# The gate's convolution moved among the own heads, the gate eight heads later, and a repeated half that starts three heads together

## The diff under test

- The convolution leaves the repeated half. Own heads 0 to 7 carry two chunks each, SiLU follows in four batches after heads 1, 3, 5 and 7; its scratch is the space of heads 14 and 15 in `att`.
- The gate of head h is computed with head h + 8, that of the last eight after all heads. Q is scaled and multiplied with the scan's result without the gate, and the gate is multiplied in later (`mgt`).
- The repeated half begins with heads 0, 1, 2 together: for each normalised pair of chunks two matmuls of each of six groups. Seven heads instead of five run on the first subtile before the second begins. Banks go round over three steps instead of two; the norm matmul of step i follows the K group of step i + 1, and uses the V bank. The own heads' Q norm follows the next head's K.
- The constants come as one DMA, after the first block of `xdup`, which is laid out in larger pieces; weights of four heads instead of two are held in `xcv`; six weight loads go ahead of the second block of `xdup` instead of two.

The core of the diff:

```diff
-HEAD0 = 5
+HEAD0 = 7
+HELD = 4
...
-STAT_AT = {0: [(1, h) for h in range(8)], 1: [(1, h) for h in range(8, 16)]}
-STAT_AT.update({5 + q: [(2, 4 * q + h) for h in range(4)] for q in range(4)})
-STAT_AT.update({9 + q: [(3, 4 * q + h) for h in range(4)] for q in range(4)})
-ROWS_AT = {2: 1, 9: 2, 13: 3}
...
-CONV_AT = {17 + h: [h] for h in range(14)}
-CONV_AT[31] = [14, 15]
-SILU_AT = {21: range(0, 4), 25: range(4, 8), 29: range(8, 12)}
+STAT_AT = {10 + q: [(2, 4 * q + h) for h in range(4)] for q in range(4)}
+STAT_AT.update({16 + q: [(3, 4 * q + h) for h in range(4)] for q in range(4)})
+ROWS_AT = {15: 2, 22: 3}
+APPLY_AT = {3: [(1, 2), (1, 3)], 4: [(1, 4), (1, 5)], 5: [(1, 6)], 6: [(1, 7)]}
...
+GLAG = 8
+SILU_AT = {1: range(0, 4), 3: range(4, 8), 5: range(8, 12), 7: range(12, 16)}
...
+        ctmp = att[:, 14 * NTOK:16 * NTOK].bitcast(F32)
...
+        MSEQ = []
+        for h in range(NCH):
+            MSEQ += [(k, h, s) for k in "kvq" for s in range(2)]
+            if h >= GLAG:
+                MSEQ += [("g", h - GLAG, s) for s in range(2)]
+        MSEQ += [("g", h, s) for h in range(NCH - GLAG, NCH) for s in range(2)]
+        MBANK = {g: n % 6 for n, g in enumerate(MSEQ)}
+        MFREE = {"k": "mkv", "v": "mvc", "q": "mqr", "g": "mg1"}
...
# TensorE, repeated half
+            def dbank(i, v):
+                return 2 * (i % 3) + v
+
+            def dnorm(i):
+                E.wait_ge(S["dsq"], i + 1)
+                E.wait_ge(S["dvc"], i + 1)
+                E.matmul(bank(dbank(i, 1)), ones1[:, :], half(sk, i % 2), start=True, stop=True).then_inc(S["dpn"], 1)
+
+            for p in range(8):
+                E.wait_ge(S["vap"], 2 * (p + 1))
+                for i in range(3):
+                    if p == 0:
+                        wait_w(E, LK[0, i])
+                    mm = part(dbank(i, 0), wbuf(LK[0, i]), lambda c: blk(c, 0), 2 * p, 2 * p + 2)
...
+                    mm = part(dbank(i, 1), wbuf(LV[0, i]), lambda c: blk(c, 0), 2 * p, 2 * p + 2)
...
+            def dgroup(i, v, p0, p1):
...
+                if p0 == 0:
+                    wait_w(E, ld)
+                    E.wait_ge(S["dln" if v else "dkv"], i - 2)
...
+                else:
+                    dgroup(i, 0, 0, 8)
+                    if i > 3:
+                        dnorm(i - 1)
+                    dgroup(i, 1, 0, 8)
                 for b, hh in STAT_AT.get(i, ()):
-                    if b == 1:
-                        E.wait_ge(S[f"xb{hh // 4}"], 16)
                     stat(b, hh)
...
# TensorE, own heads
                 for s in range(2):
+                    mgroup("k", h, s)
+                    if h:
+                        qnorm(h - 1, s)
+                    elif s == 0:
+                        dnorm(NSTEP - 1)
...
+                if h >= GLAG:
+                    if h == GLAG:
                         E.wait_ge(S["csilu"], NCH)
+                    for s in range(2):
+                        mgroup("g", h - GLAG, s)
+            for h in range(NCH - GLAG, NCH):
+                for s in range(2):
+                    mgroup("g", h, s)
...
# VectorE, own heads
             for h in range(NCH):
+                if h:
+                    main_q(h - 1)
...
+                    E.tensor_tensor(z, bank(MBANK["k", h, s]), half(sv, s), ALU.mult).then_inc(S["mkv"], 1)
+                    if s == 0 and 2 * h < NCH:
+                        conv(2 * h)
...
+                if 2 * h < NCH:
+                    conv(2 * h + 1)
+                if h >= GLAG:
+                    main_gate(h - GLAG)
+            main_q(NCH - 1)
+            for h in range(NCH - GLAG, NCH):
+                main_gate(h)
...
# ScalarE, repeated half
+            for i in range(3, NSTEP):
+                dup_sq(i)
+                if i > 3:
+                    dup_rn(i - 1)
+                stats = STAT_AT.get(i, ())
+                for b, hh in stats[:2]:
+                    main_cast(b, hh)
+                dup_v(i)
+                for b, hh in stats[2:]:
+                    main_cast(b, hh)
+                if i in ROWS_AT:
+                    ln1_rows(ROWS_AT[i])
...
# GpSimd and SyncE
-                if n == 2:
+                if n == 6:
                     for q in range(4):
...
-            wait_w(E, LV[0, 1])
+            E.wait_ge(S["xa3"], 16)
+            E.dma_start(out=cst_sb[:, :], in_=d_cst).then_inc(S["con"], 16)
+            E.dma_start(out=h128_sb[:, :], in_=d_h128).then_inc(S["coh"], 16)
+            wait_w(E, LV[0, 5])
```

More of the change, by code:

```diff
@@ L148, in build_nc @@
         S = {n: ent(nc.semaphore(n)) for n in SEMS.split()}
+        cw_sb = cst_sb[:, 0:NCH * KC]
+        cb_sb, gb2, lnwc, lnbc, gbc = [cst_sb[:, (KC + n) * NCH:(KC + n + 1) * NCH] for n in range(5)]
         epsc, onec, pnb, pne = cols[:, 0:1], cols[:, 1:2], cols[:, 2:3], cols[:, 3:4]
@@ L183, in bc2, with sqs @@
             return t.rearrange("p (o t) -> p o t", o=1).broadcast_to((128, 2, SUB))
-        def sqs(h):
-            return xcv[:, 8192 + h * SUB: 8192 + (h + 1) * SUB]
+        def sqs(b, h):
+            if b < 2:
+                return lnx[:, (NCH * b + h) * SUB:(NCH * b + h + 1) * SUB]
+            return xcv[:, h * SUB:(h + 1) * SUB]
         rcb = rc[:, :].bitcast(BF16)
@@ L302, in stat @@
                     E.wait_ge(S["asq"], (8 if b == 1 else 24) + h + 1)
-                E.matmul(bank(7), onesc[:, :], sqs(h), start=(h == 0), stop=(h == NCH - 1),
+                E.matmul(bank(7), onesc[:, :], sqs(b, h), start=(h == 0), stop=(h == NCH - 1),
                          skip_group_check=True).then_inc(S["pst"], 1)
@@ L309, in tensor @@
                 stat(0, h)
[L311 to L317, removed]
-                    for p in range(8):
-                        E.wait_ge(S["vap"], 2 * (8 * s + p + 1))
-                        mm = part(i % 2, wv, lambda c: blk(c, s), 2 * p, 2 * p + 2)
-                else:
[L322 to L331, removed]
+            def dbank(i, v):
+                return 2 * (i % 3) + v
@@ new lines, in dnorm @@
+            def dnorm(i):
[8 more added lines that the diff above has]
+                    mm = part(dbank(i, 0), wbuf(LK[0, i]), lambda c: blk(c, 0), 2 * p, 2 * p + 2)
+                    if p == 7:
+                        mm.then_inc(S["dk"], 1)
+                    if p == 0:
+                        wait_w(E, LV[0, i])
+                    mm = part(dbank(i, 1), wbuf(LV[0, i]), lambda c: blk(c, 0), 2 * p, 2 * p + 2)
+                    if p == 7:
+                        mm.then_inc(S["dv"], 1)
@@ new lines, in tensor @@
+            for hh in range(NCH):
+                E.wait_ge(S[f"xb{hh // 4}"], 16)
+                stat(1, hh)
+                if hh in (3, 7, 11):
+                    dnorm(hh // 4)
+            def dgroup(i, v, p0, p1):
+                h, s = DSTEPS[i]
+                ld = (LV if v else LK)[0, h]
+                if p0 == 0:
+                    wait_w(E, ld)
+                    E.wait_ge(S["dln" if v else "dkv"], i - 2)
+                mm = part(dbank(i, v), wbuf(ld), lambda c: blk(c, s), 2 * p0, 2 * p1)
+                if p1 == 8:
+                    mm.then_inc(S["dv" if v else "dk"], 1)
@@ new lines, in tensor @@
+            for i in range(3, NSTEP):
+                if i == HEAD0:
+                    for p in range(8):
+                        E.wait_ge(S["vap"], 2 * (8 + p + 1))
+                        for n in range(2):
+                            if p == 0 and n == 0:
+                                dgroup(i, 0, 0, 1)
+                                dnorm(i - 1)
+                                dgroup(i, 1, 0, 1)
+                            else:
+                                dgroup(i + n, 0, p, p + 1)
+                                dgroup(i + n, 1, p, p + 1)
+                elif i == HEAD0 + 1:
+                    dnorm(i - 1)
+                else:
+                    dgroup(i, 0, 0, 8)
+                    if i > 3:
+                        dnorm(i - 1)
+                    dgroup(i, 1, 0, 8)
@@ L332, in tensor, with mgroup @@
                 for b, hh in STAT_AT.get(i, ()):
-                    if b == 1:
-                        E.wait_ge(S[f"xb{hh // 4}"], 16)
                     stat(b, hh)
+            def mgroup(k, h, s):
+                n = MSEQ.index((k, h, s))
+                ld = {"k": LK.get((1, h)), "v": LV.get((1, h)), "q": LQ[h], "g": LG[h]}[k]
+                if s == 0:
+                    wait_w(E, ld)
+                if n < 6:
+                    E.wait_ge(S["dkv" if n % 2 == 0 else "dln"], [30, 30, 31, 31, 29, 29][n] + 1)
+                else:
+                    kk, hh, ss = MSEQ[n - 6]
+                    E.wait_ge(S[MFREE[kk]], 2 * hh + ss + 1)
+                if k == "g":
+                    mm = group(n % 6, wbuf(ld), lambda c: tok(xcv, c, s))
+                else:
+                    mm = group(n % 6, wbuf(ld), lambda c: lnk(c, s))
+                mm.then_inc(S["m" + k], 1)
@@ L337, in tensor, with qnorm @@
```

(255 more changed lines are left out.)

148 lines of the change are left out of this document (35 added, 113 removed).

## The program it belongs to

```python
x_conv = silu(causal_conv4(x) + conv_b)             # depthwise, 4 taps along t
q, k, v = x @ Wq.T, x @ Wk.T, x @ Wv.T              # 16 heads of 128
gate = sigmoid(x_conv @ gate_w.T + gate_b)
q, k = l2norm(q), l2norm(k)
S_t = gamma[h] * S_{t-1} + k_t * v_t                # scan along t
y = layernorm((gate * S * q) @ Wo.T)
x = x + y
# then x = x + fwht(silu(n @ W1.T) * (n @ W3.T)) @ W2.T, n = layernorm(x)
```

## The kernel as it stood

| | us |
|---|---|
| time, 3 runs | 2343.43, 2445.98, 2723.25 (median 2445.98) |
| profiled execution, its own time | 2343.87 |
| its span, slowest core (all cores 2338.5 to 2342.3) | 2342.3 |
| TensorE busy | 2240.7 (96%) |
| VectorE busy | 946.5 (40%) |
| ScalarE busy | 596.3 (25%) |
| mean granted TensorE clock, cores | 0.984 to 0.986 |

### One profiled run, no edit

How to read it: one execution, slowest core, us unless ns; L and a number is a source line. 1 busy time by engine, 2 the same in 40 slices (tenths; PEclk the granted TensorE clock), 3 DMA queues, 4 the chain that set the end, 5 groups by cost and what they waited for, 6 DMA issues and landing times.

```text
span 2342.3 us, 27795 instructions; the slowest of 8 cores (2338.5 to 2342.3 us)
## 1 busy us (share of the span) xinstructions
PE 2240.7 (96%) x10208; PEld 1000.2 (43%) x10208; DVE 946.5 (40%) x1442; ACT 596.3 (25%) x880; POOL 181.8 (8%) x344
## 2 busy tenths in 40 slices
PE   3899989999999999899999999999999989999999
PEld 1343434444444443334444444444444434444444
DVE  4778863333333225740324112411331275444443
ACT  2463655445444434421111111111111100000000
POOL 1000000000000100011000000000000000000000
PEclk7999989999999999999999999999999989999999
DMA  9633434444444563699544444444444436565652
GB/s 152 174 55 57 70 61 74 73 72 75 78 73 73 92 107 64 99 216 185 93 72 73 75 77 73 73 73 77 76 72 73 76 59 126 118 117 108 116 109 63
DMA packets 64083, 213.71 MB, mean 91 GB/s; under 512 B 7120, under 2 KB 11216, under 8 KB 63952
## 3 DMA queue, kind: packets, MB, share of 16 engines
q0 software_dynamic: 52032, 178.28, 47.2%
q1 hardware_dynamic: 11920, 33.66, 4.0%
HBM read 373.40 MB, written 16.78 MB: 167 GB/s over the span
## 4 chain that ended last, share of the span: by engine, by line
PE 84%; DVE 9%; issue 2%; DMA 2%; ACT 2%; DVEq 0%; SPq 0%; ACTq 0%; POOLq 0%
PE ps L279 62%; PE ps L494 18%; DVE rc L545 2%; DMA wring<-w 2%; PE ps L446 1%; DVE att L548 1%; DVE xcv L548 1%; DVE sc L605 1%; DVE lnx L548 0%; PE ps L303 0%; DMA h_sb<-h 0%; PE ps L296 0%; ACT xcv L806 0%; DVE rc L573 0%; DVE sc L598 0%
## 5 line engine op out<-in xcount | busy, mean ns | idle before, releaser
L279 PE MATMUL ps<-xcv,wring 128*128 128x512 bf16 x4608 | 1015.6, 380 | 13.9 <-DMA wring<-w 7.0
L279 PEld LDWEIGHTS ps<-xcv,wring 128*128 128x128 bf16 x4608 | 450.1, 98 | 561.9 <-issue 23.5
L279 PE MATMUL ps<-lnx,wring 128*128 128x512 bf16 x1536 | 341.8, 381 | 3.6 <-DVE sc L598 3.6
L279 PE MATMUL ps<-att,wring 128*128 128x512 bf16 x1152 | 269.3, 390 | 26.9 <-DVE att L548 25.6
L678 DVE TENSOR_TENSOR rd<-sc,ps 128x1024 bf16<-128x1024 bf16 x54 | 65.9, 1221 | 561.9 <-PE ps L279 561.9
L494 PE MATMUL ps<-x_sb,wring 128*128 128x512 bf16 x1024 | 234.0, 382 | 3.6 <-DVE x_sb L721 3.6
L279 PEld LDWEIGHTS ps<-lnx,wring 128*128 128x128 bf16 x1536 | 150.9, 98 | 186.9 <-issue 7.4
L954 ACT ACTIVATE sc<-ps 128x1024 bf16<-128x1024 f32 x54 | 55.3, 1024 | 662.6 <-PE ps L279 662.6
L997 POOL DMA_DIRECT2D wring<-w x212 | 112.0, 528 | 1276.2 <-PE ps L279 878.7
L279 PEld LDWEIGHTS ps<-att,wring 128*128 128x128 bf16 x1152 | 113.5, 100 | 174.4 <-issue 48.2
L494 PEld LDWEIGHTS ps<-x_sb,wring 128*128 128x128 bf16 x1024 | 100.8, 99 | 126.8 <-issue 7.9
(11 more groups left out here) (151 smaller groups left out, 1728.6 us busy)
## 6 DMA issues: line engine op xcount, KB each, us to landing
wring<-w POOLq DMA_DIRECT2D x212, 512.0 KB, 5.2
wring<-wk POOLq DMA_DIRECT2D x30, 512.0 KB, 5.5
wring<-wv POOLq DMA_DIRECT2D x30, 512.0 KB, 5.4
x_sb<-x SPq DMA_DIRECT2D x2, 4096.0 KB, 37.8
wring<-wq POOLq DMA_DIRECT2D x16, 512.0 KB, 5.1
wring<-wg POOLq DMA_DIRECT2D x16, 512.0 KB, 5.2
wring<-wo POOLq DMA_DIRECT2D x16, 512.0 KB, 7.0
res<-x_sb SPq DMA_DIRECT2D x8, 1024.0 KB, 42.7
```

Of the source, the lines that this page charges most:

```text
L279: mm = E.matmul(bank(bk), wv[:, c * 128:(c + 1) * 128], rhs(c), start=(c == 0), stop=(c == NCH - 1), skip_group_check=True)
```

## Expected

TensorE was taken to bound the kernel. Waits of 38 us nearly all removed and 13.8 us of matmuls hidden, together 52 us, less 13 given back, made 2344 - 39 = 2305 us, range 2284 to 2332.

## Timing with the edit

Change in run time: -1.2%.

The changed kernel takes 2315.19 and 2314.99 us where the kernel before takes 2343.43 and 2343.77: a ratio of 0.9878, 95% interval 0.9854 to 0.9902, 1.2% or 28.5 us faster. The times compared in this document are of executions with an undisturbed clock, and the medians of all four, 2514.91 us after (above the forecast's range) and 2394.88 before, are not, since they contain others: after the change two with a granted clock of 0.82 to 0.83 on one die beside 0.99 on the other. The profiled execution took 2315.19 us, its span is 2313.6.

The account below looks back on a forecast made before the run.

Parts of the forecast that it names:

- what is given back: Losses set against the 52 us of gain: an estimated 13 us, from casts, weight loads and SiLU batches.
- 38 us of waits: TensorE's waits in the repeated half, ahead of the own heads, at second-subtile normalisation and convolution; nearly all would go.
- The casts behind the copy of V: In statistics steps, two of the four casts now follow V's copy on ScalarE; about 8 us lost.
- SiLU between the heads: SiLU batches placed between own heads would cost 2 to 3 us.
- The second subtile's start: Normalising the second subtile in the repeated half makes TensorE wait; counted among waits nearly all removed, with no remaining price.
- The first round: At the repeated half's start, six weight loads must land before this ends; 2 to 3 us lost.
- The convolution in the repeated half: Its vector operations, 1.3 us each, stand ahead of products that free banks, making TensorE wait; moving it removes this.
- The room in the own heads: Two convolutions add 7.8 us to VectorE, about 16 in all, and should fit a gateless head of 21.6 us.
- The way to the other side: Among own heads, 48 convolution operations stall TensorE for 62 us and 38 us of waits reappear: 2405 us; slower chance 0.06.
- Three heads at once: At the repeated half's start, two more heads' 64 matmuls run under the first normalisation, winning 13.8 us.

## Looking back

### Why the prediction had the place of the gain right and its sum wrong

**The main cause.** The kernel became 28.5 us faster (2343.6 to 2315.1 us, ratio 0.9878), and more than half of it came because the convolution left the repeated half, where it made TensorE wait, for the own heads, where VectorE and ScalarE had room. With the convolution, its SiLU and the gate alone moved the kernel took 2327.2 us, about 16 us less than before. The other 12 us come from the rest of the change; the three heads that start together are 4.5 of them, since with only one head in the first round the kernel took 2319.6 us.

**The step that failed: what is given back.** The forecast took 52 us of gain (38 us of waits and 13.8 us of matmuls hidden at the start) less 13 given back, 39 in all. Measured, it is 52 less 23: 22 in the four terms below, 0.9 after the heads.
- *The casts behind the copy of V*, forecast 8 us, took 11.5: the steps with the eight statistics blocks last that much longer than their matmuls. The reason given holds for 5.0 of them: with all casts put ahead of the copy the steps became that much shorter, and the kernel took 2308.2 us. The rest was not in the forecast. It is not the casting and squaring as such, which cost TensorE nothing in the kernel before (8.85 us in three of the four steps, the matmuls alone), but, as far as the traces show, that ScalarE now does it behind the square of the step's K group instead of ahead of it.
- *SiLU between the heads*, forecast 2 to 3 us without a working: four waits of 1.6 us, 6.4 in all, and the own heads 4.9 us longer than before. With Identity in place of SiLU, and so without the table loads, the own heads were 7.1 us shorter and the kernel took 2306.5 and 2307.8 us. So it is the two table loads of 1.28 us round each batch that reach TensorE, and not the batch's length. The price could be read from the trace before, where three SiLU batches in the repeated half each left TensorE waiting for 2.4 us. That the own heads are longer by 4.9 us and not by 7.1 is a gain that the forecast did not count: their first 32 matmuls no longer take 9.56 us at a granted clock of 0.74.
- *The second subtile's start*, not priced, since all 38 us of waits were taken as gone: 17.9 us for 14.0 us of matmuls, 3.9 us. Before it had cost 10.7, part of it at a granted clock of 0.70. The trace alone shows this one.
- *The first round*, in which the first heads run beside the normalisation, forecast to give back 2 to 3 us for the six weight loads: it ended at 59.9 us with 96 matmuls where 32 had ended at 58.1, 1.8 us later. This is not the price of the loads, for which TensorE waited 5.7 us, but what was left of it after the round had begun 5.1 us earlier.

**The convolution in the repeated half: right on the place, in part on the path.** The forecast put 38 us of waits ahead of the own heads down to the second subtile's normalisation and to the convolution. From the step in which the convolution began to the own heads the kernel before took 129.5 us for 106.8 us of matmuls, 22.7 us lost; with the convolution and the gate moved alone the own heads began 20.6 us earlier, and the norm matmuls' waits for ScalarE fell from 16.8 to 3.7 us. The path was said to be VectorE, whose convolution operations stand ahead of the products that free the banks. Those products account for only 4.5 us of waits in this stretch; 13.0 us were waits for ScalarE's square of K, 7.1 of them right behind a SiLU batch and 3.4 in the last step, where ScalarE's own part of the convolution had waited 5.9 us for VectorE's. And 3.4 us of the 22.7 were no waits at all but two groups of 32 matmuls that took 8.75 us instead of 7.07 at a granted clock of 0.80 and 0.83. The forecast also named the norm's later place and the third pair of banks; with both left as before the five waits went all the same, so they were not needed for these.

**The room in the own heads: right.** It was forecast from 9.1 us of VectorE per head of 28.5 us that two convolutions would fit into a head of 21.6 us. TensorE stayed busy for 95% to 99% of those stretches with VectorE at two thirds, and it shows no wait for a convolution operation there. The way to the other side that was feared, the convolution's operations stalling TensorE among the own heads for all their 62 us, did not come.

**Three heads at once: near in sum by luck, wrong in cause.** The forecast credited the interleaving with 13.8 us, the two heads' matmuls hidden under the normalisation. The first round did hold 13.8 us more of matmuls and ended 1.8 us later, 12.0 us won. But most of the 64 matmuls are not hidden: when the last of the six weights that the three heads need is there, at 38.9 us, 86 of 96 matmuls are still ahead, and with two of the three heads put behind the round the heads were done 4.9 us later and the kernel took 4.5 us more. What else makes up the sum is an earlier first round, 28.5 instead of 33.6 us: the repeated tokens' first data reaches TensorE at 8.6 us instead of 10.7, and VectorE no longer waits 13.9 us for the constants before its first squares. About 2 us are left, and the first head's V, which now runs beside the normalisation as its K did, is an explanation of that size. The earlier start and the last 2 us are read from the traces alone; the forecast had not looked at them.

**The number.** Forecast were 2305 us, range 2284 to 2332, and 39 us of gain; measured were 2315 us and 28.5. That the change stays within 2% had been the likeliest case.

### What to carry to other kernels

Work of a side engine belongs where the bottleneck engine has long work beside it, and the place is judged from that stage's busy times, not from the kernel's average. A batch of a different function on ScalarE is priced with its two table loads, at the first result that TensorE needs behind it; here that was 1.6 us a batch. Where work is put off within a side engine's step, ask what comes ahead of it now: as far as the traces here show, casts that cost nothing ahead of a square cost TensorE time behind it. Before a gain is credited to more overlap at a start, look when the data for that work arrives; here all but 10 of 96 matmuls were still ahead then. And look at the granted clock behind a wait, since a wait can cost more than its own length.

### What the runs showed of the hardware

A table load shows as 1.28 us, and the next function begins 1.30 us after the load began, on both sides of a batch (346.91 to 348.21, 352.97 to 354.27). Four pairs of loads, 8 x 1.30 = 10.4 us, cost TensorE 7.1 us: the rest was hidden. The Trainium skill, ScalarE: Activation LUTs, section "What ACT_TABLE_LOAD costs", gives about 1283 ns for the load and about 1380 ns for a drain; the trace agrees on the load and shows no drain of that length here, and the measured 1.30 us is what counts for this kernel.

In the kernel before, the granted clock fell behind some of TensorE's waits and not behind others. Behind a wait of 2.37 us that ended at 320.86 us its mean was 0.83 up to 333.30 us, and behind waits of 3.39 and 3.59 us it was 0.74 from 337.50 to 347.10 us; the 32 matmuls that came next took 8.75 and 9.56 us instead of 7.07. Behind waits of 2.38 and 2.37 us that ended at 258.58 and 289.72 us the next 32 took 7.07.
